# Thirty recurrent layer-norm steps: the tanh of two duos done graph by graph, with a semaphore for each graph's H

### What does this kernel compute?

```python
def reference(x, adj, ...):                 # x (64, 128, 128) f32, adj (64, 128, 128) int32
    x = x + gnn(layernorm(x), adj, weight, bias)
    return x + ffn(layernorm(x), ln_w, ln_b, W, b)

def step(h, _):                             # ffn: 30 of these, one after the other
    h = h + 0.01 * jnp.tanh(h)
    h = h * jax.nn.sigmoid(h)
    h = _layernorm(h, ln_w, ln_b)           # over the last axis, 128 wide
    h = jnp.einsum('bsc,dc->bsd', h, W) + b
    return (h, None)
```

### What was edited?

Each graph's H gets its own semaphore. ScalarE's tanh of duos 0 and 3 is done as two instructions of 128x128 each; those of duos 1 and 2 stay whole. The tanh of graph 1 for the next step stands between the scaled results of graphs 3 and 5; the order behind them is 0, duo 1, 7, duo 2, 6. Products go 1, 0, 3, 5, 2, 7, 4, 6, and VectorE's results behind graph 1 go 0, 2, 7, 4, 6. GpSimd's first root operation gets a second operation, a multiplication by 1.0.

```diff
-PRODUCTS = (1, 3, 0, 5, 2, 4, 6, 7)
+PRODUCTS = (1, 0, 3, 5, 2, 7, 4, 6)
...
-        h_ready = sems("h_ready", DUOS)
+        h_ready = sems("h_ready", GRAPHS)
...
-                ts(shifted(w), variances(w), P * EPS, None, ALU.add).then_inc(root_op[w], 1)
+                ts(shifted(w), variances(w), P * EPS, 1.0, ALU.add, ALU.mult).then_inc(root_op[w], 1)
...
+            def wait_h(i, g):
+                if g in BY_ACT and i > 0:
+                    act.wait_ge(biased[g], i)
+                else:
+                    act.wait_ge(h_ready[g], i + 1)
+
             def tanh(i, j):
-                act.wait_ge(h_ready[j], i + 1)
-                for g in BY_ACT:
-                    if g // DUO == j and i > 0:
-                        act.wait_ge(biased[g], i)
-                nc.scalar.activation(T[:, j], H[:, j], ACT.Tanh, scale=1.0 / HSCALE).then_inc(tanh_ready[j], 1)
+
+                for e in range(DUO):
+                    wait_h(i, j * DUO + e)
+                nc.scalar.activation(T[:, j], H[:, j], ACT.Tanh, scale=1.0 / HSCALE).then_inc(tanh_ready[j * DUO], 1)
+
+            def tanh_of_graph(i, g):
+
+                j, e = divmod(g, DUO)
+                wait_h(i, g)
+                nc.scalar.activation(T[:, j, e], H[:, j, e], ACT.Tanh, scale=1.0 / HSCALE).then_inc(tanh_ready[g], 1)
...
+            tanh_of_graph(0, 1)
             for i in range(STEPS):
-                for stage in (tanh, silu, copy_gt):
+                tanh_of_graph(i, 0)
+                tanh(i, 1)
+                tanh_of_graph(i, 7)
+                tanh(i, 2)
+                tanh_of_graph(i, 6)
+                for stage in (silu, copy_gt):
                     for j in range(DUOS):
                         stage(i, j)
-                for g in BY_ACT:
-                    scaled_result(i, g)
+                scaled_result(i, 3)
+                if i + 1 < STEPS:
+                    tanh_of_graph(i + 1, 1)
+                scaled_result(i, 5)
...
-                if g in LAST_OF_DUO:
-                    done.then_inc((o_ready if final else h_ready)[j], 1)
-
-            LAST_OF_DUO = (0, 2, 4, 7)
+                if not final:
+                    done.then_inc(h_ready[g], 1)
+                elif g in LAST_OF_DUO:
+                    done.then_inc(o_ready[j], 1)
+
+            LAST_OF_DUO = (0, 2, 4, 6)
...
-                for g in (0, 2, 4, 6, 7):
+                for g in (0, 2, 7, 4, 6):
                     result(i, g)
...
             def h_plus_tanh(i, j):
 
-                pe.wait_ge(h_ready[j], i + 1)
+                for e in range(DUO):
+                    pe.wait_ge(h_ready[j * DUO + e], i + 1)
...
-                pe.wait_ge(tanh_ready[j], i + 1)
+                for e in range(DUO):
+                    pe.wait_ge(tanh_ready[j * DUO + e], i + 1)
```

More of the change, by code:

```diff
@@ L250, in build @@
         root_op = sems("root_op", WAVES)
-        h_ready = sems("h_ready", DUOS)
+        h_ready = sems("h_ready", GRAPHS)
         scaled = sems("scaled", GRAPHS)
         biased = sems("biased", GRAPHS)
-        tanh_ready = sems("tanh_ready", DUOS)
+        tanh_ready = sems("tanh_ready", GRAPHS)
         sum_ready = sems("sum_ready", DUOS)
@@ L577, in first_h @@
                     g = j * DUO + e
-                    last = ts(H[:, j, e], x1[:, j, e], mean_of(g), root_of(g), ALU.subtract, ALU.mult)
-                last.then_inc(h_ready[j], 1)
+                    ts(H[:, j, e], x1[:, j, e], mean_of(g), root_of(g), ALU.subtract, ALU.mult).then_inc(h_ready[g], 1)
             add_gnn(0)
@@ L614, in add_tanh @@
             def add_tanh(i, j):
-                dve.wait_ge(tanh_ready[j], i + 1)
+                dve.wait_ge(tanh_ready[j * DUO], i + 1)
                 tt(U[:, j], H[:, j], T[:, j], ALU.add).then_inc(sum_ready[j], 1)
```

### What does the profiler show before the change?

How to read it: one execution, slowest core, us unless ns; L and a number is a source line. 1 busy time by engine, 2 the same in 40 slices (tenths; PEclk the granted TensorE clock), 3 DMA queues, 4 the chain that set the end, 5 groups by cost and what they waited for, 6 DMA issues and landing times.

```text
span 165.1 us, 3840 instructions; the slowest of 8 cores (164.7 to 165.1 us)
## 1 busy us (share of the span) xinstructions
PE 159.7 (97%) x1100; PEld 139.8 (85%) x1100; DVE 146.6 (89%) x493; ACT 140.7 (85%) x442; POOL 65.3 (40%) x220
## 2 busy tenths in 40 slices
PE   7999899999999999999999999999999999999991
PEld 7887888888888888889888888889888888899880
DVE  1898999999999999999999999899999899999992
ACT  4495269999999999999999999899999899999990
POOL 4009015665433333444433433444433334444331
PEclk9999999999999999999999999999999999999999
DMA  5810000000000000000000000000000000000003
GB/s 124 235 39 4 2 0 0 8 0 0 0 2 4 0 0 2 4 0 2 0 0 4 0 2 0 8 0 0 0 4 0 2 2 0 4 0 0 0 4 127
DMA packets 1604, 2.40 MB, mean 15 GB/s; under 512 B 176, under 2 KB 816, under 8 KB 1584
## 3 DMA queue, kind: packets, MB, share of 16 engines
q1 hardware_dynamic: 1152, 1.64, 3.4%
q10 hardware_dynamic: 432, 0.52, 1.1%
HBM read 1.64 MB, written 0.52 MB: 13 GB/s over the span
## 4 chain that ended last, share of the span: by engine, by line
DVE 45%; ACT 27%; issue 13%; POOL 10%; DMA 2%; DVEq 1%; POOLq 0%; ACTq 0%
ACT T L408 17%; DVE st L443 16%; DVE root L459 9%; DVE H L632 9%; ACT V L425 5%; POOL factors L342 5%; ACT G L413 4%; POOL factors L344 4%; DVE U L616 2%; DMA x_in<-in_x 2%; DVE H L578 1%; DVE part L520 1%; DVE mask L533 1%; DVE o_sb L632 1%; DVE x L565 1%
## 5 line engine op out<-in xcount | busy, mean ns | idle before, releaser
L740 PE MATMUL ps<-w_eff,g_t 128*128 128x128 f32 x480 | 62.8, 284 | 0.0
L740 PEld LDWEIGHTS ps<-w_eff,g_t 128*128 128x128 f32 x480 | 57.4, 191 | 1.8
L632 DVE SCALAR_TENSOR_TENSOR H<-ps,root,b_row 128x128 f32<-128x128 f32 x174 | 49.7, 342 | 3.0
L408 ACT ACTIVATE T<-H 128x256 f32<-128x256 f32 x120 | 43.2, 407 | 4.1 <-DVE H L578 3.3
L443 DVE BATCH_NORM_STATS2 st<-G 128x6 f32<-128x256 f32 x120 | 43.0, 421 | 3.9 <-ACT G L413 3.0
L342 POOL TENSOR_SCALAR factors<-st 128x16 f32<-128x16 f32 x60 | 16.3, 272 | 68.1 <-DVE st L443 65.3
L729 PE MATMUL ps<-T,ident 128*128 128x256 f32 x120 | 37.5, 394 | 0.1
L725 PE MATMUL ps<-H,ident 128*128 128x256 f32 x120 | 36.0, 382 | 0.0
L417 ACT COPY g_t<-ps 128x256 f32<-128x256 f32 x120 | 35.8, 393 | 0.0
L734 PE MATMUL ps<-ident,G 128*128 128x128 f32 x240 | 32.4, 278 | 0.0
L734 PEld LDWEIGHTS ps<-ident,G 128*128 128x128 f32 x240 | 27.5, 140 | 4.9
(11 more groups left out here) (51 smaller groups left out, 64.0 us busy)
## 6 DMA issues: line engine op xcount, KB each, us to landing
out<-o_sb SPq DMA_DIRECT2D x2, 256.0 KB, 2.4
adj_in<-in_adj ACTq DMA_DIRECT2D x2, 128.0 KB, 4.0
x_in<-in_x SPq DMA_DIRECT2D x2, 128.0 KB, 3.9
x_in<-in_x SPq DMA_DIRECT2D x1, 256.0 KB, 6.6
adj_in<-in_adj ACTq DMA_DIRECT2D x1, 256.0 KB, 6.9
gw_sb<-in_L_gnn_weight SPq DMA_DIRECT2D x1, 256.0 KB, 7.1
rows<-in_vectors SPq DMA_DIRECT2D x1, 256.0 KB, 6.3
fw_sb<-in_L_ffn_W SPq DMA_DIRECT2D x1, 64.0 KB, 7.0
```

The source lines that it names most:

```text
L408: nc.scalar.activation(T[:, j], H[:, j], ACT.Tanh, scale=1.0 / HSCALE).then_inc(tanh_ready[j], 1)
L632: done = stt(out=(o_sb if final else H)[:, j, e], in0=result_ps(g), scalar=root_of(g), in1=x1b[:, j, e] if final else b_row[:], op0=ALU.mu ...
L740: nc.tensor.matmul(result_ps(g), g_t[:, j, e], w_eff[:], start=True, stop=True).then_inc(product_ready[g], 1)
```

### How long did it take before?

| | before |
|---|---|
| median time of 3 runs | 168.33 us (167.41 to 168.98) |
| time of the profiled execution | 167.17 us |
| its span | 165.1 us (cores: 164.7 to 165.1) |
| TensorE busy | 159.7 us, 97% |
| VectorE busy | 146.6 us, 89% |
| ScalarE busy | 140.7 us, 85% |
| GpSimd busy | 65.3 us, 40% |
| ScalarE, tanh L408, x120 | 43.2 us, 407 ns each |
| ScalarE, V L425, x60 | 22.1 us, 368 ns each, 8.7 us idle before them |
| GpSimd, first root operation L342, x60 | 16.3 us, 272 ns each |

### What was expected?

The prediction took the steps to be bound by a loop through four engines. From 168.33 us it added 0.46 at the start, took off 0.3 for the stretch and 0.6 for GpSimd and waits: about 167.9 us, between 165.4 and 170.2.

### Did it help?

Run time went down by 1.0%.

| | before | changed |
|---|---|---|
| median of the runs, first comparison | 168.66 us | 166.05 us |
| ratio, 95% interval | | 0.9897 (0.9855 to 0.9939) |
| median of the runs, second comparison | 167.86 us | 166.53 us |
| ratio, 95% interval | | 0.9906 (0.9871 to 0.9942) |
| one step, starts of its first statistics, median over all cores | 4.618 us | 4.583 us |

The account below looks back on a forecast made before the run.

Parts of the forecast that it names:

- within 1%: Whole kernel: the case that its time stays within 1% of the time before, chance 0.42.
- faster by over 1%: Whole kernel: the case that it gets more than 1% faster, chance 0.35.
- both terms of it: Each step: 0.01 to 0.02 us less behind the second V, and -0.02 us for GpSimd's second operation and freer waits.
- ScalarE is full in the loop but for 0.25 us, and four engines, not one, bind it.: Steps: a loop through four engines binds them; ScalarE idles in it only 0.25 us, while the second V awaits its root.
- The tanh of graph 1 just fits the hole before the second V.: ScalarE before the second V: one 128-column tanh fits between H at 95.70 us and V at 96.03 us, without delaying V.
- The stretch behind the second V gets shorter by 0.01 to 0.02 us.: ScalarE, second V to first silu: -0.12 us for a tanh gone, +0.11 us for a start added; about -0.3 us over 29 steps.
- A second operation on GpSimd, -0.02 us a step with the freer waits.: GpSimd's first root operation and waits on single graphs: unpriced, together set at -0.02 us a step, -0.6 us.
- Once, at the start, 0.46 us more.: Start, behind the last H: three tanh (0.23, 0.35, 0.23 us) where one of 0.35 us stood, 0.46 us more.
- The way to the slower side: Stretch behind the second V: a one-graph tanh takes 0.27 us, the stretch grows by 3 x 0.04 us; kernel 172.0 us.

### Why was the prediction right, and where its steps missed?

The forecast was 167.9 us, between 165.4 and 170.2 us, with "within 1%" as the likeliest case and "faster by over 1%" behind it. The kernel took 166.05 us, a ratio of 0.9897 (0.9855 to 0.9939): inside the range, faster as forecast, by more than its middle, and on the border of the two cases. The fall of a step was forecast at about 0.03 us and measured at 0.035 us. This closeness is luck in part: both terms of it were too small, and a limit that the forecast did not have cut off what they gave.

**The main cause of the outcome.** A regular step fell from 4.618 to 4.583 us. Before, a loop set it that leads from the statistics over GpSimd's and VectorE's root to the second V on ScalarE (the scaled result of graph 5), and over the tanh and the first silu back to the statistics. Two parts of the change each shorten this loop, by 0.07 and by 0.06 us. One is GpSimd's first root operation, 0.27 to 0.21 us: with it alone the second V starts 2.53 us behind the statistics instead of 2.60 us, a step takes 4.588 us, and the kernel 0.9939 (0.9894 to 0.9985) of the time before. The other is the new order with the split tanh: ScalarE's stretch from the second V to the first silu fell from 1.62 to 1.56 us, and with the order alone a step takes 4.582 us and the kernel 0.9938 (0.9907 to 0.9970). Either part brings the loop below what TensorE allows, so each alone gives nearly the whole gain of a regular step.

**Why they don't add up.** From the statistics of the first step to those of the last it was 134.91 us before, 133.78 us with the second operation alone, 133.86 us with the order alone and 133.55 us with both: 1.4 us less, not the 2.2 us of a sum. (The times in themselves don't decide this, as 0.988, the product of the two ratios, lies inside both intervals of the changed kernel, 0.9855 to 0.9939 and 0.9871 to 0.9942.) What stops the gain shows in the distances between the starts of TensorE's records. Without the waits that differ between the kernels they add up to 4.52 us a step in all of them. The kernel before waits 0.05 us in the sum of duo 3, for its tanh, and 0.05 us in the product of graph 3. With the second operation alone, and likewise in the changed kernel with the old product order, the wait in the sum is gone, that in the product stays and 0.02 us come up in the transposes: 4.588 us, and the first silu starts 0.05 us behind the end of TensorE's sum of duo 0. This is a second loop: silu, copies, products, the sum of duo 0, and the silu again. In the changed kernel the wait in the product is gone, and the sum of duo 3 waits 0.06 us for the tanh of graph 6: 4.583 us. This is a third loop: the product of graph 3, now the third, its V, the tanh of graph 1, the second V, the other tanh, and TensorE again. The root has no part in it: with the slower and with the faster root operation the second V starts 2.63 us behind the statistics and a step takes the same. An estimate of the loop through the root without the faster operation: 2.60 us to the second V, 1.56 us to the first silu and 0.40 us from there to the next statistics are 4.56 us, less than 4.583 us.

**What the new order is worth beside the second operation.** Little. It takes 0.23 us off the stretch of steps (133.78 to 133.55 us) and costs 0.40 us at the start; the median span of a core is 163.9 us with the second operation alone and 164.05 us with both. The ratios, 0.9939 and 0.9906, have overlapping intervals.

**"ScalarE is full in the loop but for 0.25 us, and four engines, not one, bind it."** The loop is right for the kernel before. But ScalarE also waited 0.10 us a step for GpSimd's bias of graph 5 ahead of the tanh of duo 2, which no idle time shows, as the tanh overlap. And it missed that TensorE, 97% busy, set a second limit only 0.03 us away.

**"The tanh of graph 1 just fits the hole before the second V."** Wrong for the changed kernel, right with the old order of products. V of graph 3 waits for its product, now third in TensorE's order, so it starts 0.17 us later, the tanh behind it too, and the second V is held up: 2.63 us behind the statistics, where it starts at 2.53 us with that tanh moved behind it. Moved so, a step takes 4.602 us, 0.02 us more. With products 1, 3, 0 first the tanh fits and V is not held up, and a step takes 4.588 us, no less than with the second operation and no tanh in the hole. So filling the hole gave a step next to nothing.

**"The stretch behind the second V gets shorter by 0.01 to 0.02 us."** This term was mis-sized: the stretch fell by 0.06 us, from 1.62 to 1.56 us. The sum was not consistent in itself either: its five new distances, three of 0.23 us and two of 0.35 us, are 1.39 us, and the four of before took 97.65 - 96.30 = 1.35 us in its rows, so its own prices gave +0.04 us. The prices were too high. The 0.35 us between whole tanh was a mean that held the 0.10 us wait for GpSimd; free of it the distance is 0.32 us. A tanh of one graph takes 0.20 us, not the estimated 0.23 us. The wait for graph 5 is gone, as the tanh of graph 7 stands ahead of the tanh of duo 2 and fills the time, but a new one of 0.08 us stands ahead of the tanh of duo 1, for GpSimd's bias of graph 3. So the waits gave back only 0.02 us, and the narrower tanh the other 0.04 us. This division is read from the traces; no run took its parts one by one. With the old tanh and only the new order of the first products, beside the second operation, the tanh of duo 2 started 0.09 us behind GpSimd's last bias addition again and a step took 4.595 us against 4.588 us.

**"A second operation on GpSimd, -0.02 us a step with the freer waits."** The direction was right and the size too small: the operation fell by 0.06 us, and by itself took 0.03 us off a step. In the Trainium skill, GPSIMD Engine Reference, section 3.1 (Elementwise — side-by-side cycle accounting), a loop body with up to two operations per element is bound by the port, so by it the second one is free. The measurement goes further than free: 213 ns with it and 272 ns without. In the changed kernel it took nothing more off a regular step, and 0.3 us off the whole stretch, in its longer steps.

**"Once, at the start, 0.46 us more."** Nearly right: 0.72 us from the last H's tanh to the first silu, where it was 0.32 us, so 0.40 us. The parts add up to what was measured: 133.55 - 134.91 = -1.36 us in the steps, +0.40 us at the start, -0.08 us from the last step's first statistics to the end of the span (6.60 to 6.52 us, means of the cores) make -1.04 us, and the median span of a core fell from 165.1 to 164.05 us. The time fell by more, from 167.86 to 166.53 us. Another 0.24 us of it lies outside the span: the measured time was 2.02 us above the slowest core's span before and 1.78 us in the changed kernel. The three other kernels with the split tanh had 1.77 to 1.82 us there, the two others with whole tanh 2.01 and 2.02 us. What makes this difference is not shown, and the forecast had no term for it.

**The way to the slower side**, a tanh of one graph at 0.27 us, did not come about: 0.20 us.

### What carries over to other kernels?

Where a loop of several engines sets the step, look for the next loop before adding up gains: here two repairs took 1.1 us each off the steps and 1.4 us together, since two other loops through TensorE lay only 0.03 us below the first. Before a mean distance of instructions is used as the cost of one, check whether a wait is hidden in it: instructions that overlap show no idle time for a wait of 0.10 us. Splitting an operation lets a ready piece stand ahead of one that still waits, but look for where the wait goes: here one of 0.10 us went and one of 0.08 us came. An idle gap on a full engine is worth filling only if what ends it does not move with the filling, and only if that engine sets the step. And where the slowest of eight cores is measured, the median span of a core tells small changes apart that the time does not.

### What did the runs show of the hardware?

GpSimd's tensor-scalar operation on 128x16 f32 took 272 ns with one operation (addition) and 213 ns with two (addition, multiplication by 1.0), within 2 ns in all runs that had either form. With one operation it took 261 ns for the first wave and 286 or 287 ns for the second, with two 211 to 214 ns for either. What makes the shorter form slower is not shown. On ScalarE a tanh of 128 columns was recorded with 298 ns and let the next instruction start after 0.20 us; one of 256 columns with 409 ns and 0.31 to 0.32 us, so half the width saved 0.11 us both ways.
